# Chunk 0 of a fused two-layer kernel: experts by batch halves in fp32, weights loaded over two queues, and split products in the mixing layer from chunk 3 on

**Profile.** One profiled execution on the slowest core, in us unless ns is written; L12 is line 12 of the kernel. 1 busy time (PEld: TensorE's weight loads), 2 busy tenths in 40 slices (PEclk: granted clock), 3 DMA queues, 4 the chain that ended last, 5 costly groups with the idle time before them and its releaser, 6 DMA issues.

```text
span 160.6 us, 4030 instructions
## 1 busy us (share of the span) xinstructions
PE 152.4 (95%) x1233; PEld 147.8 (92%) x1233; DVE 113.5 (71%) x486; ACT 98.5 (61%) x247; POOL 64.8 (40%) x163
## 2 busy tenths in 40 slices
PE   7988999999999999999999999999999999999970
PEld 7967678999999999999999999999999999999970
DVE  2589689789879848974799469845897486566451
ACT  3133875955883998558947793779365945842420
POOL 7307854406818781426060705451425407003002
PEclk9999999999999999999999999999999999999999
DMA  3439910000000000000010001010000010100101
GB/s 83 125 80 327 288 36 0 0 0 8 0 2 4 0 0 14 25 0 0 2 37 0 2 6 33 0 37 0 0 0 6 2 33 4 33 0 0 39 0 33
DMA packets 8453, 5.05 MB, mean 31 GB/s; under 512 B 1640, under 2 KB 7920, under 8 KB 8432
## 3 DMA queue, kind: packets, MB, share of 16 engines
q1 hardware_dynamic: 8224, 4.73, 10.5%
q10 hardware_dynamic: 144, 0.07, 0.1%
q0 software_dynamic: 64, 0.00, 0.0%
HBM read 3.74 MB, written 1.05 MB: 30 GB/s over the span
## 4 chain that ended last, share of the span: by engine, by line
PE 87%; DVE 5%; POOL 3%; issue 2%; POOLq 1%; DVEq 0%
PE D L762 35%; PE Z L748 8%; PE Z L750 8%; PE Z L749 8%; PE KR L593 7%; PE AT L593 5%; PE QK L593 3%; PE D L597 3%; PE TV L593 2%; PE Z L739 1%; PE Z L740 1%; PE Z L743 1%; PE AT L590 1%; POOL rstd L259 1%; DVE csum L914 1%
## 5 line engine op out<-in xcount | busy, mean ns | idle before, releaser
L762 PE MATMUL D<-w_sb,hid 128*128 128x128 f32 x504 | 66.1, 276 | 0.0
L762 PEld LDWEIGHTS D<-w_sb,hid 128*128 128x128 f32 x504 | 61.6, 191 | 0.3
L553 ACT ACTIVATE hid<-Z 128x512 f32<-128x512 f32 x64 | 37.9, 594 | 32.2 <-PE D L762 25.0
L1078 DVE SCALAR_TENSOR_TENSOR res<-D,gates,res 128x128 f32<-128x128 f32 x126 | 38.3, 345 | 20.7 <-PE D L762 19.3
L748 PE MATMUL Z<-x_hi,w_hi 128*128 128x256 f32 x112 | 36.7, 328 | 0.0
L750 PE MATMUL Z<-x_hi,w_lo 128*128 128x256 f32 x112 | 31.5, 281 | 0.0
L749 PE MATMUL Z<-x_lo,w_hi 128*128 128x256 f32 x112 | 31.5, 281 | 0.0
L259 POOL TENSOR_TENSOR rstd<-var_eps,neg_half 128x2 f32<-128x2 f32 (+1 forms) x32 | 25.0, 781 | 3.6 <-POOL var_eps L293 1.6
L293 POOL TENSOR_SCALAR var_eps<-moments 128x2 f32<-128x2 f32 x36 | 7.1, 198 | 37.5 <-DVE moments L816 26.6
L749 PEld LDWEIGHTS Z<-x_lo,w_hi 128*128 128x128 f32 x112 | 21.3, 190 | 0.2
L748 PEld LDWEIGHTS Z<-x_hi,w_hi 128*128 128x128 f32 x112 | 21.2, 189 | 0.3
(11 more groups left out here) (132 smaller groups left out, 260.5 us busy)
## 6 DMA issues: line engine op xcount, KB each, us to landing
x_rows<-in_L_attn_x SPq DMA_DIRECT2D x8, 128.0 KB, 3.0
w_sb<-in_L_ffn_w SPq DMA_DIRECT2D x1, 1024.0 KB, 6.4
out<-res SPq DMA_DIRECT2D x7, 128.0 KB, 1.8
att_w<-in_L_ffn_in_proj_w SPq DMA_DIRECT2D x1, 192.0 KB
mix_w<-in_L_attn_Wk SPq DMA_DIRECT2D x1, 64.0 KB, 2.2
mix_w<-in_L_attn_Wv SPq DMA_DIRECT2D x1, 64.0 KB, 2.3
mix_w<-in_L_attn_Wr SPq DMA_DIRECT2D x1, 64.0 KB, 2.2
mix_w<-in_L_attn_Wo SPq DMA_DIRECT2D x1, 64.0 KB, 2.2
```

The lines of the kernel that those rows point to most:

```text
L553: nc.scalar.activation(hid[:, k % HG, :, :].rearrange("p t n -> p (t n)"), Z[k % 2][:, :], ACT.Gelu).then_inc(hid_set, 1)
L762: last = nc.tensor.matmul(D[k % 2][:, b * P:(b + 1) * P], hid[:, k % HG, t, b * P:(b + 1) * P], w2_sb[:, e, t, :], start=(t == 0), stop=(t ...
L1078: last = dve.scalar_tensor_tensor(out=res[:, c, b, :], in0=D[k % 2][:, b * P:(b + 1) * P], scalar=gates[:, c, b, e:e + 1], in1=res[:, c, b ...
```

**Timings so far.**

| what | before |
|---|---|
| median time of three runs | 161.97 us |
| the profiled execution's own time, and its span | 162.35 us, 160.6 us |
| TensorE busy | 152.4 us, 95% of the span |
| VectorE busy | 113.5 us, 71% |
| ScalarE busy | 98.5 us, 61% |
| GpSimd busy | 64.8 us, 40% |
| granted TensorE clock | 1.0 |

**Computes.**

```python
# layer 1: mixing, B=2, T=1024, C=128
xn = layernorm(x) * ln_gamma + ln_beta
k, v, r = xn @ Wk.T, xn @ Wv.T, xn @ Wr.T
kv = k * v
csum = cumsum(kv * td ** t, axis=1)                 # td = sigmoid(time_decay)
wkv = tf * kv + td * shift_by_one(csum)             # tf = sigmoid(time_first)
x = layernorm(x + (sigmoid(r) * wkv) @ Wo.T)
# layer 2: S=2 positions, b=1024, H=128, 16 heads, 8 experts of width 256, top 2
hn = layernorm(x) * ln1_w + ln1_b
q, k, v = split(hn @ in_proj_w.T + in_proj_b)
attn = softmax(causal(q @ k.T / sqrt(8))) @ v       # over the two positions
x1 = x + attn @ out_proj_w.T + out_proj_b
hn2 = layernorm(x1) * ln2_w + ln2_b
gates = keep_top2(softmax(hn2 @ router_w.T))
y = sum_e(gates[:, e] * (gelu(hn2 @ w1[e]) @ w2[e]))
x = layernorm(x + x1 + y)
```

**Patch.** Chunk 0's eight experts run as sixteen half steps, first all eight for batch entry 0 and then all eight for batch entry 1. Their up products are plain fp32 instead of three split products, and the layer norm, the router and the transposes of chunk 0 are made by halves too. Batch entry 0's half of `x1` is formed without waiting for `xb_rows(0)`, from the rows of the first layer (`x1_terms`, `x1_first`). From chunk 3 on the three products with `Wk`, `Wv` and `Wr` are split into float32r parts, for which ScalarE and VectorE make the high and low parts. `Wk` and `Wr` are loaded from ScalarE's queue. The lists of all engines are in a new order, there are 23 multiplications by ones in place of 33, and the variance of the last chunk's last norm is made by VectorE. The diff is cut: the reordered lists are shown only at their beginnings, and the router's steps, which take a half or a chunk by number, are left out.

```diff
@@ -192,7 +206,7 @@
                     sp.dma_start(x_rows[:, c], x_view[:, c]).then_inc(ld_x[n], 16)
 
             load_x(0, 0, 1)
-            for n, w in enumerate((Wk, Wv, Wr, Wo)):
+            for n, w in ((1, Wv), (3, Wo)):
                 sp.dma_start(mix_w[:, n, :], w).then_inc(ld_mix_w, 16)
             for v, col in ((gamma, GAMMA), (beta, BETA)):
                 sp.dma_start(col, column(v)).then_inc(ld_mix_cols, 16)
...
@@ -279,15 +294,27 @@
                 pool.wait_ge(var1_second_set, 1)
                 pool.tensor_tensor(rstd[:, 1, 0, 1], var_eps[:, 1, 0, 1], neg_half[:, 1], ALU.pow).then_inc(rstd1_both, 1)
 
+            def rstd2_half(b):
+                pool.wait_ge(var2_half[b], 1)
+                pool.tensor_tensor(rstd[:, 2, 0, 0, b:b + 1], var_eps[:, 2, 0, 0, b:b + 1], neg_half[:, 0, b:b + 1],
+                                   ALU.pow).then_inc(rstd2_half_set[b], 1)
+
...
+            def rstd3_last():
+                c = NC - 1
+                pool.wait_ge(out_set, c + 1 - R)
+                pool.wait_ge(var3_last_set, 1)
+                pool.tensor_tensor(rstd[:, 3, c % R, 0], var_eps[:, 3, c % R, 0], neg_half[:, 0], ALU.pow).then_inc(ln_rstd[3], 1)
 
...
             constants(); identity(); load_decay(); head_blocks_below(); head_blocks_above(); rstd0(0); sigmoid_exp()
-            variance0(1); rstd0(1); negate_mean0(1); shift0(1); negate_mean1(0); rstd1_first(); rstd1_second()
-            shift1(0); variance0(2); rstd0(2); negate_mean0(2); shift0(2); variance0(3); xb_rows(0); rstd0(3)
-            wkv_ins(1); negate_mean0(3); shift0(3); res_rows(0); rstd2(0); variance1(1); rstd1(1); negate_mean1(1)
...
+            variance0(1); negate_mean0(1); rstd0(1); shift0(1); negate_mean1(0); rstd1_first(); rstd1_second()
+            shift1(0); wkv_ins(1); variance0(2); negate_mean0(2); rstd0(2); shift0(2); rstd2_half(0); res_rows(0)
+            variance1(1); rstd1(1); negate_mean1(1); rstd2_half(1); shift1(1); wkv_ins(2); variance0(3)
+            negate_mean0(3); rstd0(3); xb_rows(1); shift0(3); res_rows(1); variance2(1); rstd2(1); negate_mean2(1)
+            shift2(1); variance1(2); rstd1(2); negate_mean1(2); shift1(2); xb_rows(2); wkv_ins(3); variance0(4)
...
 
         @block.scalar
         def _(act):
+            for n, w in ((0, Wk), (2, Wr)):
+                nc.scalar.dma_start(mix_w[:, n, :], w).then_inc(ld_mix_w, 16)
             nc.scalar.preload_act_table(ACT.Gelu)
 
...
+            def high_mix():
+                act.wait_ge(mix_wT_set, 1)
+                nc.scalar.copy(mix_hi[:, :, :], mix_wT[:, 0:3, :]).then_inc(mix_hi_set, 1)
+
+            def high_xn(c):
+                act.wait_ge(xnT_set, c)
+                wait(act, v_made, c + 1 - R)
+                wait(act, r_made, c + 1 - R)
+                nc.scalar.copy(xn_hi[:, c % R, :], xnT[:, c % R, :]).then_inc(xn_hi_set, 1)
 
...
+            def hnT_first(b):
+                act.wait_ge(ld_cols, 7 * 16)
+                act.wait_ge(hn_turned_first[b], 1)
+                affine(hnT[:, 0, 2 * b, :], (Z[0], QK)[b][:, 0:TB], LN1W, LN1B).then_inc(hnT_first_set[b], 1)
+
...
+            def gelu_half(s):
+                act.wait_ge(z_made, s + 1)
+                wait(act, down_done, s - HG + 1)
+                nc.scalar.activation(hid[:, s % HG, :, 0:P], Z[s % 2][:, 0:N].rearrange("p (t n) -> p t n", t=FT),
+                                     ACT.Gelu).then_inc(hid_set, 1)
 
...
-            mix_weights(); k_copy(0); att_weights(); r_gate(0); rout_weights(); value_out_weights(); xn_rows(1)
-            xnT_cols(1); hnT_cols(0); xp_rows(0); q_copy(0); k_copy(1); xn_rows(2); score_tanh(0); high_w1(0)
...
+            mix_weights(); high_mix(); att_weights(); k_copy(0); value_out_weights(); rout_weights(); r_gate(0)
+            xn_rows(1); xnT_cols(1); k_copy(1); r_gate(1); hnT_first(0); hnT_first(1); xp_rows(0); q_copy(0)
+            high_w1(0); score_tanh(0); xn_rows(2); high_w1(1); xnT_cols(2); high_w1(2); logits_copy(0); high_w1(3)
+            route_tanh(0); soft_den(0); route_best(0); gelu_half(0); gelu_half(1); k_copy(2); gelu_half(2)
...
+            def project_split(dst, n, c):
+                nc.tensor.matmul(dst, mix_hi[:, n, :], xn_hi[:, c % R, :], start=True, stop=False)
+                nc.tensor.matmul(dst, mix_hi[:, n, :], xn_lo[:, c % R, :], start=False, stop=False)
+                return nc.tensor.matmul(dst, mix_lo[:, n, :], xn_hi[:, c % R, :], start=False, stop=True)
+
+            def split_k(c):
+                pe.wait_ge(mix_lo_set, 1)
+                pe.wait_ge(xn_lo_set, c + 1 - SPLIT)
+                pe.wait_ge(u_set, c)
+                project_split(KR[:, 0:N], 0, c).then_inc(k_made, 1)
+
...
+            def turn_hn_first(b):
+                if b == 0:
+                    pe.wait_ge(value_out_set, 1)
+                pe.wait_ge(hn_first_set, b + 1)
+                turn((Z[0], QK)[b][:, 0:P], hn[:, 0, b, :]).then_inc(hn_turned_first[b], 1)
+
...
+            def make_o_first():
+                pe.wait_ge(value_out_set, 1)
+                pe.wait_ge(att_b_set, 1)
+                pe.wait_ge(hnT_first_set[0], 1)
+                project(Z[1][:, 0:P], hnT[:, 0, 0, :], value_out_wT[:, :]).then_inc(o_first_made, 1)
+
...
+            def turn_hn2_half(b):
+                pe.wait_ge(hn2_half_set, b + 1)
+                if b == 0:
+                    pe.wait_ge(rout_wT_set, 1)
+                turn((D[0], AT)[b][:, b * P:(b + 1) * P], hn2[:, 0, b, :]).then_inc(hn2_turned_half[b], 1)
+
...
+            def up_half(s):
+                e, b = s % E, s // E
+                if s == 0:
+                    pe.wait_ge(ld_w1, 16)
+                    pe.wait_ge(x1_begun, 1)
+                wait(pe, hid_set, s - 1)
+                pe.wait_ge(hn2T_half_set, b + 1)
+                for t in range(FT):
+                    last = project(Z[s % 2][:, t * P:(t + 1) * P], w1_sb[:, e, t * P:(t + 1) * P], hn2T[:, 0, b * P:(b + 1) * P])
+                last.then_inc(z_made, 1)
+
+            def down_half(s):
+                e = s % E
+                if s == 0:
+                    pe.wait_ge(ld_w2, 16)
+                    pe.wait_ge(logits_set, 1)
+                pe.wait_ge(hid_set, s + 1)
+                wait(pe, y_set, s - 1)
+                for t in range(FT):
+                    last = nc.tensor.matmul(D[s % 2][:, 0:P], hid[:, s % HG, t, 0:P], w2_sb[:, e, t, :], start=(t == 0),
+                                            stop=(t == FT - 1))
+                last.then_inc(down_done, 1)
+
...
-            begin_busy(10); turn_mix_weights(); turn_xn(0); keep_busy(2); make_k(0); make_v(0); turn_att_weights()
-            make_r(0); turn_rout_weights(); fold_value_out(); keep_busy(5); make_mix(0); fold_att_bias()
-            keep_busy(7); turn_xn(1); keep_busy(1); turn_hn(0); make_k(1); make_v(1); make_qo(0); make_kv(0)
-            keep_busy(1); make_score(0); make_r(1); turn_xn(2); make_att(0); keep_busy(5); make_v(2); keep_busy(2)
-            make_mix(1); turn_hn2(0); make_k(2); make_logits(0); make_r(2); up(0); up(1); turn_xn(3); up(2); up(3)
-            down(0); turn_hn(1); down(1); make_qo(1); make_mix(2); make_kv(1); up(4); make_score(1); up(5); up(6)
...
+            begin_busy(7); turn_mix_weights(); keep_busy(1); turn_xn(0); keep_busy(2); turn_att_weights(); make_k(0)
+            make_v(0); fold_value_out(); turn_rout_weights(); make_r(0); keep_busy(6); turn_xn(1); make_mix(0)
+            fold_att_bias(); make_v(1); make_k(1); keep_busy(1); make_r(1); keep_busy(1); turn_hn_first(0)
+            turn_hn_first(1); make_o_first(); make_q_first(); make_kv(0); keep_busy(1); make_score(0); keep_busy(3)
+            make_att(0); turn_hn2_half(0); turn_xn(2); keep_busy(1); make_mix(1); make_logits(0); make_v(2)
+            up_half(0); up_half(1); make_k(2); up_half(2); up_half(3); make_r(2); up_half(4); down_half(0)
+            up_half(5); down_half(1); up_half(6); down_half(2); turn_hn2_half(1); up_half(7); down_half(3)
+            turn_hn(1); make_logits(1); up_half(8); down_half(4); down_half(5); make_qo(1); up_half(9); make_mix(2)
+            make_kv(1); up_half(10); down_half(6); make_score(1); up_half(11); down_half(7); up_half(12)
...
+            def low_mix():
+                dve.wait_ge(mix_hi_set, 1)
+                dve.tensor_tensor(mix_lo[:, :, :], mix_wT[:, 0:3, :], mix_hi[:, :, :].bitcast(F32), ALU.subtract).then_inc(mix_lo_set, 1)
+
+            def low_xn(c):
+                dve.wait_ge(xn_hi_set, c + 1 - SPLIT)
+                wait(dve, v_made, c + 1 - R)
+                wait(dve, r_made, c + 1 - R)
+                dve.tensor_tensor(xn_lo[:, c % R, :], xnT[:, c % R, :], xn_hi[:, c % R, :].bitcast(F32),
+                                  ALU.subtract).then_inc(xn_lo_set, 1)
 
...
+            def x1_terms(b):
+                dve.wait_ge(shift_set[1], 1)
+                dve.wait_ge(att_b_set, 1)
+                dve.wait_ge(o_first_made, 1)
```

(114 more changed lines are left out.)

407 lines of the change are left out of this document (226 added, 181 removed).

**Forecast.** TensorE was taken to bound the kernel. Start -4.9, added products +1.4, work moved later +1.2, split products -1.4, waits +0.6, last variance -0.2 sum to -3.3 us: from 161.97 to about 158.6 us, range 156.6 to 161.0 us.

**Effect.** Change in run time: +0.39%.

The changed kernel takes 162.13 us, the median of 18 runs (161.98 to 164.01); beside it the kernel before took 161.84 us, the median of 18 runs (161.49 to 162.35). The ratio of the means is 1.0039, with a 95% interval of 1.0020 to 1.0057: 0.4% slower, where 2% faster was forecast. The medians are 0.3 us apart; the rest of the 0.4% is the five long runs. Thirteen of the changed kernel's runs lie between 161.98 and 162.19 us, five between 163.26 and 164.01 us.

A forecast was written before the change was run, and what follows sets the result against it.

The forecast's parts named there:

- the first expert's start: Start of the kernel: TensorE begins the first expert near 21.5 us in place of 26.40 us, 4.9 us earlier.
- TensorE bounds the kernel, and is never idle from the first expert on: From the first expert product at 26.40 us on: TensorE never idle, the late stretch 10.00 us busy of 10.00.
- The weights on two queues give 0.9 us: Kernel start: two of four mixing weight loads on the other queue, last issue two times 0.43 us sooner, counted 0.9 us.
- Batch entry 0 need not wait for the attention, and the lists are shorter: Before the first expert: 2.1 us saved by not waiting for the attention, 1.9 us by the new lists.
- The added work: TensorE after its first expert: 1.4 us for half up products, 1.2 us moved behind it, 1.4 us less from split products.
- The waits: Chunk 0, where VectorE must serve two routers and sixteen sums: 0.6 us allowed.
- The tail gives 0.2 us back: End of the kernel: the last variance made on VectorE saves 0.2 us.
- The strongest way to the other side: Chunks 0 and 1: TensorE stalls 4 us, not 0.6 us, giving about 162.5 us; slower by over 0.3% had chance 0.06.

**Why the prediction was wrong.**

The main cause: the first expert did come four microseconds earlier (22.09 against 26.05 us), but TensorE then took 3.4 us longer to its last product, 132.8 in place of 129.4 us. 1.5 us of that is added work and 1.9 us is waiting. With batch entry 1's norm of chunk 0 put ahead of the router on VectorE and ahead of chunk 1's norm on GpSimd, and nothing else changed, the kernel took 161.22 in place of 162.13 us: half of the waiting was the order of those two lists. With the old start put back instead (all weights on SyncE's queue, ten fillers, that is multiplications of ones by ones, ahead of the first transposes in place of seven, and the old first steps) it took 161.49 us. Each of the two alone costs more than the 0.3 us by which the changed kernel lost to the kernel before (medians of 162.13 and 161.84 us). Both mends together were not tried.

The forecast was a gain of 3.3 us and the medians show a loss of 0.3 us. Of these 3.6 us, 1.3 lie in waits that were put too low, 0.9 in the first expert's start, 0.7 in the reference point, 0.4 in the tail and 0.3 in the added work.

Step by step:

- **TensorE bounds the kernel, and is never idle from the first expert on.** Right for the late stretch, which is 10.00 us busy of 10.00 in both traces; and with plain fp32 products in place of the split ones in the mixing layer of all chunks the kernel took 162.94 us, 0.8 us more, although that took steps off VectorE and ScalarE. Wrong for the first experts after the change: from 28 to 32 us TensorE was busy 3.29 us of 4.00.
- **The weights on two queues give 0.9 us.** Wrong, in sign too. The prediction took an issue 0.9 us sooner for a gain of as much, and looked only at the weights. Their transposes did begin 0.6 us sooner (4.86 against 5.47 us). But the first chunk of x lands 0.67 us later (statistics at 3.56 against 2.89 us), and the first norm hangs on x. The same two loads moved to ScalarE's queue in the kernel before, by themselves, took it from 161.59 to 162.22 us, and its statistics began at 3.53 us. The Trainium skill (DMA: Bandwidth & Descriptors, "Issuing engines are not separate DMA queues") states that transfers started by different engines run on the same DMA engines and interleave, and that only the issuing time is saved. This case agrees: 0.94 us of issuing was saved and x came 0.67 us later.
- **Batch entry 0 need not wait for the attention, and the lists are shorter.** Right in direction. The prediction gave the whole start 4.9 us, 0.9 us of them from the queues; it came 3.96 us earlier, and with the old start put back 4.38 us earlier (21.67 us). Up to 0.7 us of the last figure may not be the change's: in that trace TensorE's rate rose earlier than in those of the kernel before, as told under the reference point.
- **The added work.** Nearly right: +1.2 us forecast, +1.5 us counted. Each of the fifteen products split in three saves 0.077 us (two times 0.217 less three times 0.119), 1.15 us in all and not 1.4.
- **The waits.** This term was mis-sized most: 0.6 us allowed, 1.9 us found. The prediction thought of VectorE's load, two routers and sixteen sums, and did not follow batch entry 1's rows through the lists. Their moments are ready at 22.67 us, GpSimd makes the reciprocal root of their variance at 26.90 us, and their transpose begins at 28.66 us, with TensorE idle for 0.67 us. The order of the lists was this half of the waits, as the run of 161.22 us shows. Of the other half, 0.5 us near 118 us is a Gelu behind a layer norm in ScalarE's list, and it is absent from the trace without split products; the small waits in chunk 0's half steps stay open.
- **The tail gives 0.2 us back.** Wrong: it costs 0.2 us. From the sums of the last expert but one to the two last normalizations it is 3.35 us (154.26 to 157.61 us) in place of 3.16 us (154.82 to 157.98 us). With its variance made by VectorE the way from the last moments to GpSimd's reciprocal root became 0.08 us shorter (0.72 in place of 0.80 us). But in VectorE's new list the statistics of entry 0 stand between the two last sums, and the second sum begins 0.60 us behind the first, in place of 0.27 us. That this order is what costs the time is read from the traces; no run put it back.
- **The reference point.** The trace of before was of an execution of 162.35 us, the highest of its 18 runs, whose median is 161.84 us; the changed kernel's was its lowest, 161.98 us, 0.15 us under its median. The sum of the steps between the two traces is -3.96 + 1.5 + 1.9 + 0.2 = -0.4 us, which is also what their two times say. So a gain of 0.4 us between two traces is a loss of 0.3 us between medians. What makes an execution of before long is, as far as the traces tell, a late rise of TensorE's rate: with the same first steps, the first product with `Wk` starts at 7.77 us where four transposes still take 1.06 us, and at 7.06 us where they take 0.60 us. No execution of before near 161.55 us was profiled, so this is inferred.
- **The long runs.** Not foreseen. Five of the changed kernel's 18 runs took 163.3 to 164.0 us. In the one trace of such a run (of the variant without split products) the mixing weights came late, TensorE stood idle 1.05 us behind its seven fillers, and it then ran at half rate until about 9 us. With ten fillers none of ten runs was long, nor with the old start; with seven, nine of 45 over four kernels were. That points at the gap, but it is not shown: ten runs are few, and the kernel before with only the second queue, which has ten fillers, had runs of 162.87 and 163.23 us.

The strongest way to the other side that the prediction named was a stall of TensorE by 4 us in chunks 0 and 1, and a time of 162.5 us; being slower had a chance of 0.06. The time is close to what came, the mechanism only in part: the stall was 1.9 us, and the start, the reference point and the tail did the rest. So the closeness of the time is in part luck.

**What to carry to other kernels.**

When a piece of work is cut in halves so that the bound engine can start sooner, follow the second half's rows through the list of every engine they cross, and put each of its steps where its input becomes ready; 0.9 us lay in three entries of the lists here. Before spreading loads over queues, find which load the first step waits for, since the others then compete with it. Look where the profiled execution lies among the timed ones before taking a sum of a few tenths of a microsecond from it.

**What the runs showed of the hardware.**

- The same twenty first instructions of TensorE, the ten fillers, were followed by transposes at half rate in the two traces of the kernel before (four in 1.06 us) and at full rate in that of the changed kernel with the old start (four in 0.60 us). These are the two levels of TensorE's clock, 1.2 and 2.4 GHz. The trace's record of the upper level begins at 7.22 and 6.83 us in the two traces of before and at 5.06 us in the other, and there the distance of two 128-column fp32 instructions falls from 0.21 to 0.11 us. Until then TensorE had worked without a gap from 1.05 us on in all three. The profile's table by stretch gives 1.00 for the clock from 0 us on, so the lower level has to be read from these distances. The Trainium skill (TensorE: Matmul & The Clock Gate, "What's actually happening") describes the lower level as the default and activity as what lifts it, and says that the moment varies from run to run. The traces agree.
- After a gap of 1.05 us in that first activity, in the changed kernel without split products, the upper level came only at 9.2 us, and the run (164.08 us) was 1.1 us above its median.
- Two loads of 64 KB moved to a second queue delayed a load of 128 KB, which had been issued at the same time as the first of them (0.80 us), by 0.64 to 0.67 us in each of two kernels.
